# A feature-crossing kernel: GpSimd's loops written out, with constant waits and no additions ahead of its accumulating DMAs

**Profiler page.** The page is one execution under the profiler, slowest core; times in us unless marked ns, Lnnn a source line. Parts: engine busy times, 40 slices in busy tenths (PEclk is TensorE's granted clock), DMA queues, the critical chain, the costliest instruction groups (busy, mean ns, idle before and its releaser), DMA issues.

```text
span 2864.2 us, 55058 instructions
## 1 busy us (share of the span) xinstructions
PE 2786.2 (97%) x18996; PEld 2766.3 (97%) x18996; DVE 2635.1 (92%) x1939; ACT 1501.6 (52%) x1880; POOL 979.2 (34%) x950
## 2 busy tenths in 40 slices
PE   3899999999999999999999999999999999999998
PEld 3899999999999999999999999999999999999996
DVE  4899999999999999999999999999999999998993
ACT  3455555555555555555555555555555555555552
POOL 3333333333333333333333343333333344333000
PEclk8999999999999999999999999999999999999999
DMA  6433333333333333333333333433433433333321
GB/s 171 106 75 88 94 83 85 93 86 83 95 85 83 95 85 83 96 85 81 95 87 81 98 84 81 99 83 80 100 85 78 101 80 81 95 84 83 93 56 24
DMA packets 288864, 250.22 MB, mean 87 GB/s; under 512 B 33343, under 2 KB 287359, under 8 KB 288738
## 3 DMA queue, kind: packets, MB, share of 16 engines
q1 hardware_dynamic: 213192, 196.72, 24.3%
q0 software_dynamic: 66304, 45.92, 12.4%
q10 hardware_dynamic: 9344, 7.27, 0.9%
HBM read 140.74 MB, written 4.20 MB: 51 GB/s over the span
## 4 chain that ended last, share of the span: by engine, by line
PE 87%; issue 7%; DMA 2%; POOL 1%; DVE 1%; SPq 1%; ACT 1%; POOLq 0%; ACTq 0%; DVEq 0%
PE acc L755 58%; PE acc L757 27%; PE z_ps L772 1%; POOL gathered L424 1%; PE hid_ps L768 1%; DMA acc_copy<-acc_copy 1%; DVE product L676 1%; DVE tails L681 0%; DMA x_pairs<-x_rows 0%; PE acc L814 0%; POOL wait_taker L432 0%; SPq L354 0%; DMA gathered<-in_table,rows_now 0%; PE hid_ps L837 0%; ACT heads L503 0%
## 5 line engine op out<-in xcount | busy, mean ns | idle before, releaser
L755 PE MATMUL acc<-weights,heads 126*128 126x400 f32 (+1 forms) x9088 | 2710.4, 366 | 52.1 <-issue 34.4
L757 PE MATMUL acc<-weights,tails 126*128 126x200 f32 (+1 forms) x9088 | 2324.8, 256 | 0.0
L503 ACT ACTIVATE heads<-product 126x1024 fp32r<-126x1024 f32 (+2 forms) x1152 | 1202.2, 1048 | 1101.3 <-PE acc L757 535.9
L755 PEld LDWEIGHTS acc<-weights,heads 126*128 126x128 f32 (+1 forms) x9088 | 1717.7, 189 | 55.4 <-issue 42.7
L757 PEld LDWEIGHTS acc<-weights,tails 126*128 126x128 f32 (+1 forms) x9088 | 1745.2, 192 | 0.0
L681 DVE TENSOR_TENSOR tails<-product,heads 126x1024 fp32r<-126x1024 f32 (+2 forms) x1152 | 1349.5, 1204 | 3.4 <-ACT heads L503 2.2
L676 DVE TENSOR_TENSOR product<-hid_rep,x_rep 126x2048 f32<-126x2048 f32 x512 | 1172.1, 2289 | 112.7 <-PE acc L757 74.3
L432 POOL TENSOR_TENSOR wait_taker<-wait_taker 1x1 f32<-1x1 f32 x192 | 114.4, 596 | 1619.7 <-ACT acc_copy L509 1619.7
L424 POOL DMA_INDIRECT gathered<-in_table,rows_now x300 | 453.6, 1512 | 91.1 <-issue 91.1
L514 ACT ACTIVATE y_relu<-acc_copy 128x400 f32<-128x400 f32 x192 | 102.4, 533 | 196.0 <-DMA acc_copy<-acc_copy 194.1
L433 POOL DMA_DIRECT2D acc_copy<-acc_copy x192 | 191.7, 998 | 1.6 <-issue 0.3
(11 more groups left out here) (23 smaller groups left out, 126.6 us busy)
## 6 DMA issues: line engine op xcount, KB each, us to landing
x_rep<-x_rows SPq DMA_DIRECT2D x512, 120.0 KB
hid_rep<-hid SPq DMA_DIRECT2D x512, 120.0 KB
x_pairs<-x_rows SPq DMA_DIRECT2D x192, 280.0 KB
acc_copy<-acc_copy POOLq DMA_DIRECT2D x192, 200.0 KB
hid_rep<-hid SPq DMA_DIRECT2D x512, 5.0 KB
x_pairs<-x_rows SPq DMA_DIRECT2D x64, 120.0 KB
raw_weights<-in_w ACTq DMA_DIRECT2D x12, 500.0 KB, 8.5
gathered<-in_table,rows_now POOLq DMA_INDIRECT x300
```

The costliest lines, as they stand in the source:

```text
L503: act.activation(heads[0:rows, ring % HEADS_RING, 0:tiles, :], product[0:rows, ring % PRODUCT_RING, 0:tiles, :], ACT.Copy).then_inc(heads_ ...
L755: nc.tensor.matmul(acc[:, at.parity, c, 0:2 * LAYER], dims(heads[0:rows, ring % HEADS_RING, k, :], c), w, start=(q == 0 and k == 0), stop= ...
L757: last = nc.tensor.matmul(acc[:, at.parity, c, LAYER:2 * LAYER], dims(tails[0:rows, ring % PRODUCT_RING, k, :], c), w[:, 0:LAYER], start=F ...
```

**Timings so far.**

| | before |
|---|---|
| time, median of 3 runs (lowest to highest) | 2865.26 us (2864.87 to 2867.71) |
| the profiled execution: time, span | 2865.88 us, 2864.2 us |
| granted clock of TensorE, mean | 0.993 |
| PE busy | 2786.2 us, 97% |
| DVE busy | 2635.1 us, 92% |
| ACT busy | 1501.6 us, 52% |
| POOL busy | 979.2 us, 34% |
| L432, the addition ahead of the DMA, x192 | 114.4 us busy, 596 ns each |
| L433, the accumulating DMA's issue, x192 | 191.7 us busy, 998 ns each |
| L451, the copy of row numbers, x60 | 59.0 us busy, 983 ns each |

**Task.**

```python
e = stack([tbl_f[ids[:, f]] for f in range(40)], axis=1)      # 512 x 40 x 32
h, outs = e, []
for i, (W, bias) in enumerate(layers):                        # W: 200 x (fields of h * 40)
    x = einsum('bhd,bmd->bhmd', h, e).reshape(B, -1, D)
    y = relu(einsum('oi,bid->bod', W, x) + bias[None, :, None])
    if i != 2:
        h, direct = split(y, 2, axis=1)
    else:
        direct = y
    outs.append(direct)
z = concatenate(outs, axis=1).sum(-1)                         # 512 x 400
h = maximum(concatenate([z, dense_ctx], axis=1) @ W_top1 + b_top1, 0)
h = maximum(h @ W_top2 + b_top2, 0)
return h @ W_top3
```

**Change tried.** GpSimd's loops are unrolled when the program is built, so every wait has a constant and the gathers take their row numbers from `rows_all` itself. The additions on `wait_taker` are gone; where one raised `blocks_stored`, a memset of a one-element column of `marker` does. Before the first loop, the wait for the first block's stores stands behind the first accumulation and not ahead of it. The other engines' programs are the same.

```diff
-        rows_now = sb("rows_now", [128, FLD_DMA], I32)
-        wait_taker = sb("wait_taker", [1, 3])
+        marker = sb("marker", [1, blocks])
...
             def add(s):
 
                 pool.wait_ge(acc_copied, s + 1)
-
-                above_zero(pool, waits_taken, s)
-                pool.tensor_tensor(wait_taker[:, 1:2], wait_taker[:, 0:1], wait_taker[:, 0:1], ALU.add).then_inc(waits_taken, 1)
                 pool.dma_start(acc_copy[:, :, 0:LAYER], acc_copy[:, :, LAYER:2 * LAYER],
                                accum_op=ALU.add).then_inc(y_summed, 16)
 
-            pool.memset(wait_taker[:, :], 0.0).then_inc(taker_set, 1)
-            pool.wait_ge(taker_set, 1)
             pool.wait_ge(rows_ready, 1)
             for b in range(FIRST):
                 for k in range(FLD_DMA):
                     gather(b, k, rows_all[:, b, k:k + 1], first_gathered[b])
-            pool.wait_ge(first_stored[0], STORES)
             add(0)
             for b in range(1, FIRST):
                 pool.wait_ge(first_stored[b], STORES)
-            pool.tensor_tensor(wait_taker[:, 2:3], wait_taker[:, 0:1], wait_taker[:, 0:1], ALU.add).then_inc(blocks_stored, FIRST - 1)
-            pool.wait_ge(blocks_stored, FIRST - 1)
-
-            with pool.Fori(FIRST, blocks) as b:
+            pool.memset(marker[:, 0:1], 0.0).then_inc(blocks_stored, FIRST - 1)
+            pool.wait_ge(first_stored[0], STORES)
+
+            for b in range(FIRST, blocks):
                 first = 1 + (b - FIRST) * 3
-                pool.tensor_copy(rows_now[:, :], rows_all[:, bass.ds(b, 1), :].rearrange("p c k -> p (c k)")).then_inc(rows_copied, 1)
-                pool.wait_ge(rows_copied, b - (FIRST - 1))
                 add(first)
                 for k in range(FLD_DMA):
-                    gather(0, k, rows_now[:, k:k + 1], x_gathered)
+                    gather(0, k, rows_all[:, b, k:k + 1], x_gathered)
                 pool.wait_ge(x_gathered, (b - (FIRST - 1)) * GATHERS)
                 add(first + 1)
                 add(first + 2)
                 for part in stored_parts(b, 0):
                     pool.dma_start(*part).then_inc(x_stored, 16)
                 pool.wait_ge(x_stored, (b - (FIRST - 1)) * STORES)
-                pool.tensor_tensor(wait_taker[:, 2:3], wait_taker[:, 0:1], wait_taker[:, 0:1], ALU.add).then_inc(blocks_stored, 1)
-                pool.wait_ge(blocks_stored, b)
-            done = 1 + (blocks - FIRST) * 3
-            with pool.Fori(done, total_slots) as s:
+                pool.memset(marker[:, b:b + 1], 0.0).then_inc(blocks_stored, 1)
+            for s in range(1 + (blocks - FIRST) * 3, total_slots):
                 add(s)
```

More of the change, by code:

```diff
@@ L174, in cin_kernel @@
         rows_ready = sem("rows_ready")
-        rows_copied = sem("rows_copied")
-        taker_set = sem("taker_set")
-        waits_taken = sem("waits_taken")
         x_gathered = sem("x_gathered")
```

**Estimate beforehand.** The prediction took TensorE's matmuls to bound the kernel, so only the two ends would gain: 2865.26 - 0.44 - 0.13 = 2864.7 us, with a range of 2861.0 to 2867.5 us.

**Outcome.** The kernel needs nearly the same time, 0.41% less.

| | before | after |
|---|---|---|
| time, median of 6 runs each (lowest to highest) | 2865.07 us (2860.27 to 2874.38) | 2854.01 us (2852.50 to 2856.30) |
| ratio, 95% interval | | 0.9959 [0.9945, 0.9974] |
| span of the profiled execution | 2864.2 us | 2854.0 us |
| POOL busy | 979.2 us | 858.8 us |

The change made the kernel 11 us faster, 0.41%, and its runs lie closer together. The profiled spans differ by 10.2 us.

A forecast was written before the change was run, and what follows sets the result against it.

The forecast's parts named there:

- That TensorE sets the pace: From 200 to 2700 us TensorE's matmuls bound the kernel, busy for 2492.38 of 2500 us at a granted clock of 1.00.
- ScalarE's waits for the DMA are hidden: Before its relu ScalarE waits 118 times, 175.3 us, from 200 to 2700 us; shortening these waits is worth about zero.
- That 7.6 us was the most to be had between 200 and 2700 us: What TensorE leaves unused there, 7.6 us, caps any gain from GpSimd's work, and little of it is GpSimd's.
- That the addition of 6.28 us at 2635 us had passed: Ahead of an accumulating DMA, even this long addition was taken to be hidden by heads and tails made ahead.
- the premise that stalls up to 6 us are hidden: In GpSimd's blocks, stalls up to 6 us cost nothing; of one of 8 us, 2 us would pass.
- The two ends: Only the second accumulation at the start, 0.44 us, and the last at the very end, 0.13 us, lie on the path.
- queues are full at the start: At the start, full queues may shift the time by a few microseconds, with a little more room below than above.
- The way to a slower kernel: GpSimd stalls fetching 60 straight blocks; six stalls of 8 us give 2877 us; slower by over 0.2% has chance 0.05.

**Why the prediction was wrong.**

**The main cause.** The change gained 11 us (2865.07 to 2854.01 us), and the gain is that of the one-element additions ahead of the accumulating DMAs, three of them above all. Such an addition needs 0.18 us, but it reads SBUF, and at times it doesn't get through until a run of VectorE's instructions with two SBUF inputs ends. In the trace before that took 5.64, 5.78 and 6.28 us, at 2336, 2381 and 2635 us. Each time the DMA, the relu and the input of TensorE came some 4 us later than usual. From 2325 to 2700 us TensorE idled for 7.62 us, all behind these three, and ran at the lower clock behind the last, a granted clock of 0.50 from 2645 to 2650 us. It did 78 matmuls fewer than in the kernel after, 11.3 us in all; at the start it was 0.9 us ahead. With these additions alone put back into the program without loops, 36 of them took over 2 us and the kernel 3016.19 us. With the same additions behind the DMAs it took 2854.80 us, although 47 were over 2 us, and with a memset in their place 2854.37 us. So an addition costs time only where it stands between the wait and the DMA, and a memset costs none there. The loops by themselves were not run without the additions. From 200 to 2325 us, with loops and without a long addition, the kernel before did as many matmuls as the kernel after.

The Trainium skill, "SBUF — State Buffer", section "Who interferes with whom", says that a VectorE instruction with two SBUF inputs contends with a GpSimd instruction that reads SBUF, and not with one that only writes it. The runs agree: of the 192 additions of the kernel before 188 ended within 0.1 us after the end of a VectorE instruction, and 192 memsets took 88 to 91 ns. That it is the read which counts rests on this page, as the memset differs from the addition in its operation too. In the Trainium skill, "SBUF — State Buffer", section "Summary: rules for kernel authors", the second of such a pair to issue is blocked until the first finishes. Here the measurement goes further: the addition at 2635.00 us waited for the instruction that was running and for four behind it.

**That TensorE sets the pace, and that ScalarE's waits for the DMA are hidden,** was right of the usual ones. In the kernel after these waits are no shorter, 218.7 us against 194.1 us, and the median from the copy of `acc` to the relu went from 4.94 to 5.08 us.

**That 7.6 us was the most to be had between 200 and 2700 us, and little of it GpSimd's,** is the step that failed. Its 7.6 us of idle time were three stops, of 2.1, 2.0 and 3.6 us, each behind a long addition, and after the change TensorE was idle for nothing in that stretch: all 7.6 us were GpSimd's. To take the idle time for the bound was wrong as well. What is lost in busy time doesn't show in it, some 2 us of slower matmuls behind the last stop among it, and it made 11.3 us of the 7.6.

**That the addition of 6.28 us at 2635 us had passed** without harm was inferred from the small sum of idle time, and it was false. The waits of TensorE in that stretch name a stop of 3.6 us ahead of its matmuls into `z_ps`, and VectorE's `y_fold`, which they read, waited for the relu of that very slot. The row was the key to the result, and it was taken as evidence against it. A duration thirteen times the usual 0.47 us was given the price of the usual one. With it falls the premise that stalls up to 6 us are hidden: the relu had waited 6.0 us for the DMA there.

**The two ends, from which 0.44 and 0.13 us were to come,** gave nothing in sum. In the second slot the relu did come sooner, 9.78 us after the copy of `acc` against 10.25 us. Yet by 200 us the kernel after was 0.9 us behind; it has a gather there that took 11.18 us, at 121.51 us, and whether that is why isn't shown. In the last slot it took 3.63 us before and 3.79 us after; the mean issue of these DMAs went from 998 to 1249 ns. That queues are full at the start, from which the range was drawn, no row shows; the DMA engines were busy for 0.49 of the first 200 us.

**The way to a slower kernel, code of a long straight program fetched late,** didn't show: one queue moved more instruction code, 0.12 MB against 0.08 MB, but TensorE had no idle time from 200 to 2700 us.

**The spread** of the kernel before, 2854.37 to 2884.22 us over 28 runs, fits a number of long additions that changes from run to run, with 2854 us as the time without any that costs. Only one of its executions has a trace, so this is inferred.

**What to carry to other kernels.**

Look at the longest of a group of small instructions, not at its mean, wherever one stands between a wait and the DMA or engine that others wait for; set its end beside the ends of VectorE's instructions. A GpSimd instruction that only has to carry a wait or a signal is better a memset than an addition, or none, where VectorE works on two SBUF inputs nearly without a break as here. A stop of TensorE can cost slower matmuls on top of its idle time, so compare matmuls done per stretch and not only busy time.

**What was not expected of the hardware.**

- A one-element addition on GpSimd was held for up to 6.56 us ahead of an accumulating DMA, 11.0 us behind one and 22.85 us at the end of a block, through several of VectorE's instructions. The issue of an accumulating DMA on the same engine was not held (1182 to 1342 ns, all 192 of the kernel after). A gather took up to 11.18 us there; why isn't shown.
- Most additions got in at the first end of a VectorE instruction, others not at three or four such ends in a row, and that of 22.85 us not at 16. What decides it stays open.
- How many were held depends strongly on small things of GpSimd's program: 5 with the loops, 24 with the same work written out, 36 without the copies and the additions at the end of a block, 44 with a memset ahead of each, by one trace each. Written out with the additions ahead of the DMAs alone, the kernel is 5.2% slower than the kernel before, with all of the old work 1.7%. The additions' price depends on the form of the program around them.
